# Half-size dense jobs and value products in TensorE's slot schedule of a transformer block

### What is the reference?

```python
x = x + attention(layernorm(x))
x = x + ffn(layernorm(x))
...
q = rope(x @ Wq.T)  # 32 half-heads of size 8; k alike; v: 16 heads of size 16
o1 = softmax(q1 @ k1.T * scale) @ v
o2 = softmax(q2 @ k2.T * scale) @ v
attn = o1 - lam * o2
attn = attn * rsqrt(mean(attn * attn) + EPS) * gamma * (1 - LAMBDA_INIT)
return attn @ Wo.T
...
g = silu(x @ w1q.T) * (x @ w3q.T)
return g @ w2q.T
```

### What was edited?

Dense jobs of six kinds (QK, V, OP, A, B, DN) are cut into two parts: the first part runs at the end of the slot before the table's, the second in the table's slot. The bank of each job is no longer taken in turn but by a small allocator that gives the bank that has been free longest. The tables have new places. The first value chunk of a quad is done whole in slot 0; the other three are cut into two column halves, one in each of the slots 2 to 7. Two writes and a few GpSimd operations change places. The loop's last iterations run jobs whole, as before. Other jobs (V, OP) are cut in the same way as those shown.

```diff
-PV_SLOTS = (0, 2, 4, 6)
 TILES = 16 * QUADS
 S_BANKS = [n % 3 for n in range(TILES - 1)] + [1]
 
...
-X1T_AT = (7, 8)
-QK_AT = (9, 11, 13, 15)
-AT_AT = (18, 19)
-OP_AT = (21, 23)
-X2T_AT = (31, 33)
-A_AT = (35, 39, 43, 47, 53, 59)
-B_AT = (37, 41, 45, 51, 55, 61)
-DN_AT = (3, 4, 5, 6)
-V_AT = (29, 62)
+X1T_AT = (8, 9)
+QK_AT = (12, 14, 16, 18)
+AT_AT = (19, 20)
+OP_AT = (23, 25)
+X2T_AT = (31, 32)
+A_AT = (37, 41, 45, 49, 53, 57)
+B_AT = (39, 44, 47, 52, 55, 60)
+DN_AT = (1, 3, 5, 7)
+V_AT = (28, 30)
 LN1_AT = (1, 3, 4)
-LN2_AT = (23, 27, 28)
-ROPE_AT = {13: (0, 6), 18: (6, 11), 20: (11, 14), 24: (14, 16)}
-CAST_AT = {18: (0, 1), 24: (2, 3)}
+LN2_AT = (25, 28, 28)
+ROPE_AT = {16: (0, 6), 22: (6, 11), 30: (11, 14), 37: (14, 16)}
+CAST_AT = {21: (0, 1), 36: (2, 3)}
...
-ORDER = [job for t in sorted(JOBS) for job in JOBS[t]]
-BANK = {job[1:]: n % 2 for n, job in enumerate(ORDER)}
+IN_TWO = ("QK", "V", "OP", "A", "B", "DN")
+BUSY = {"AT": 2, "X2T": 2, "A": 2}
+
+
+def pieces_at(t, i):
+
+    if i >= B:
+        return [job + (part,) for job in jobs_at(t, i) for part in range(2)]
+    first = [job + (0,) for job in jobs_at(t + 1, i) if job[1] in IN_TWO]
+    return ([job + (0,) for job in jobs_at(t, i) if job[1] not in IN_TWO] + [job + (1,) for job in jobs_at(t, i)] + first)
+
+
+def _banks():
+
+    bank, free = {}, [0, 0]
+    for t in range(8 * QUADS):
+        for _, name, n, part in pieces_at(t, 0):
+            if part == 0:
+                end = t + (name in IN_TWO)
+                bank[name, n] = min(range(2), key=lambda x: free[x])
+                assert free[bank[name, n]] <= t, (name, n, t)
+                free[bank[name, n]] = end + BUSY.get(name, 1)
+    return bank
+
+
+BANK = _banks()
...
                     if pre:
                         if k == 2:
                             write_parts(0, i + 1)
-                        if k == 3:
+                        if k == 4:
                             write_parts(1, i + 1)
-                        if k == 4:
                             for q in range(4):
                                 load_stack(i + 1, q)
                         if k == 5:
...
-            def values(b, q, c):
+            def values(b, q, c, half):
+
                 pe.wait_ge(exp_done, 128 * b + 16 * q + 4 * c + 4)
                 if q == 0 and c == 0:
                     pe.wait_ge(pre_used, NPRE * b + NPRE)
                 if c == 0:
                     wait(pe, o_copied, 8 * b + q)
+                cols = slice(0, T) if c == 0 else slice(half * (T // 2), half * (T // 2) + T // 2)
                 for slot in range(4):
                     head = 2 * q + slot // 2
-                    mm = pe.matmul(o_bank[32 * slot:32 * slot + VD + 1, :], v_sb[:, b % 2, c, head, :],
-                                   probs[:, q % 2, c, slot, :], start=(c == 0), stop=(c == NT - 1))
-                mm.then_inc(pv_done, 1)
+                    mm = pe.matmul(o_bank[32 * slot:32 * slot + VD + 1, cols], v_sb[:, b % 2, c, head, :],
+                                   probs[:, q % 2, c, slot, cols], start=(c == 0),
+                                   stop=(c == NT - 1 and half == 1))
+                if c == 0 or half == 1:
+                    mm.then_inc(pv_done, 1)
 
...
-            def dense(name, n, b):
-                d = take_bank(name, n, b)
+            def dense(name, n, b, part=None):
+
+                if part != 1:
+                    taken[name, n] = take_bank(name, n, b)
+                d = taken[name, n]
+                halves = range(2) if part is None else (part,)
+                if name not in IN_TWO and part == 1:
+                    return
...
                 elif name == "QK":
-                    pe.wait_ge(pre_used, NPRE * b + QK_READY)
-                    for c in range(EC):
+                    if part != 1:
+                        pe.wait_ge(pre_used, NPRE * b + QK_READY)
+                    for c in halves:
                         for w, a in PASSES:
                             mm = pe.matmul(d[:, :], wqk_parts[:, w, c, n, :], xhT[:, a, c, :],
                                            start=(c == 0 and (w, a) == PASSES[0]), stop=(c == EC - 1 and (w, a) == PASSES[-1]))
-                    mm.then_inc(pre_ready, 1)
+                    if part != 0:
+                        mm.then_inc(pre_ready, 1)
...
                 elif name in "AB":
-                    pe.wait_ge(post_used, NPOST * b + POST_USED["X2T", 1] + 1)
-                    for c in range(EC):
-                        for part in range(2):
+                    if part != 1:
+                        pe.wait_ge(post_used, NPOST * b + POST_USED["X2T", 1] + 1)
+                    for c in halves:
+                        for a in range(2):
                             mm = pe.matmul(d[0:HB, :], t13[:, "AB".index(name), c, n * HB:n * HB + HB],
-                                           x2T[:, part, c, :], start=(c == 0 and part == 0),
-                                           stop=(c == EC - 1 and part == 1))
-                    mm.then_inc(post_ready, 1)
+                                           x2T[:, a, c, :], start=(c == 0 and a == 0),
+                                           stop=(c == EC - 1 and a == 1))
+                    if part != 0:
+                        mm.then_inc(post_ready, 1)
                 elif name == "DN":
-                    for m in range(NB):
+                    for m in (h * NB // 2 + j for h in halves for j in range(NB // 2)):
                         if n == 0:
                             pe.wait_ge(glo_done, NB * b + m + 1)
-                        for part in range(2):
-                            mm = pe.matmul(d[:, 0:E], gT[:, part, m, n * P:n * P + P], t2[:, m, :],
-                                           start=(m == 0 and part == 0), stop=(m == NB - 1 and part == 1))
-                    mm.then_inc(down_ready, 1)
+                        for a in range(2):
+                            mm = pe.matmul(d[:, 0:E], gT[:, a, m, n * P:n * P + P], t2[:, m, :],
+                                           start=(m == 0 and a == 0), stop=(m == NB - 1 and a == 1))
+                    if part != 0:
+                        mm.then_inc(down_ready, 1)
 
...
+                    value_quad = (i, k - 1) if k else (i - 1, QUADS - 1)
+                    has_values = att if k else post
                     if att:
                         transposed_scores(i, k, m)
-                    if m in PV_SLOTS and (att if k else post):
-                        values(*((i, k - 1) if k else (i - 1, QUADS - 1)), PV_SLOTS.index(m))
-                    for cat, name, n in jobs_at(t, i):
+                    if m != 1 and has_values:
+                        values(*value_quad, m // 2, m % 2)
+                    for cat, name, n, part in pieces_at(t, i):
                         if runs(cat, name, n, att, pre, post, down):
                             b, q = job_batch(cat, name, n, i)
-                            dense(name, q, b)
+                            dense(name, q, b, part)
 
...
-                    if t % 8 == 5 and (att if k >= 2 else post):
-                        out_normalise(*job_batch("att", "OT", k, i))
                     if pre and t == LN1_AT[2]:
                         layer_norm(0, x_pre, x1n, i + 1)
                     if pre and t in ROPE_AT:
                         rope_ops(i + 1, *ROPE_AT[t])
                     if post and t == LN2_AT[2]:
                         layer_norm(1, x2, x2n, i - 1)
+                    if t % 8 == 5 and (att if k >= 2 else post):
+                        out_normalise(*job_batch("att", "OT", k, i))
```

More of the change, by code:

```diff
@@ L110 @@
 LAST_JOBS = {}
-for _t, _jobs in JOBS.items():
+for _t, _jobs in sorted(JOBS.items()):
     for _cat, _name, _n in _jobs:
@@ L465, in _ @@
             last_on_bank = {}
+            taken = {}
             def take_bank(name, n, b):
@@ L537, in dense @@
                                            start=(c == 0 and (w, a) == PASSES[0]), stop=(c == EC - 1 and (w, a) == PASSES[-1]))
-                    mm.then_inc(pre_ready, 1)
+                    if part != 0:
+                        mm.then_inc(pre_ready, 1)
                 elif name == "V":
-                    for t in range(2 * n, 2 * n + 2):
+                    for t in (2 * n + h for h in halves):
                         for c in range(EC):
@@ L560, in dense @@
                 elif name == "OP":
-                    pe.wait_ge(post_used, NPOST * b + POST_USED["AT", 1] + 1)
-                    for t in range(2 * n, 2 * n + 2):
+                    if part != 1:
+                        pe.wait_ge(post_used, NPOST * b + POST_USED["AT", 1] + 1)
+                    for t in (2 * n + h for h in halves):
                         for c in range(EC):
```

### What does the profiler show before the change?

One profiled execution on the slowest core, in us unless ns is written; L12 is line 12 of the kernel. 1 busy time (PEld: TensorE's weight loads), 2 busy tenths in 40 slices (PEclk: granted clock), 3 DMA queues, 4 the chain that ended last, 5 costly groups with the idle time before them and its releaser, 6 DMA issues. The chain is left out here.

```text
span 1038.9 us, 18247 instructions
## 1 busy us (share of the span) xinstructions
PE 907.7 (87%) x6150; PEld 334.3 (32%) x6150; DVE 874.6 (84%) x1658; ACT 729.9 (70%) x1379; POOL 605.2 (58%) x1110
## 2 busy tenths in 40 slices
PE   4289988889998899989998899989999899989957
PEld 2112222233342333433342333433343333333334
DVE  4997788889988899889988999889987999899224
ACT  2116787778877788678877788678867888778703
POOL 1103854587556855586657854686657855355642
PEclk9656799999999999999999999999999999999978
DMA  5310121102020112002020112002020111000000
GB/s 185 119 44 2 40 75 42 32 32 73 22 62 23 62 52 73 21 32 72 22 83 22 43 52 73 22 32 73 22 82 32 37 48 52 22 3 2 21 21 21
DMA packets 41918, 47.93 MB, mean 46 GB/s; under 512 B 3894, under 2 KB 34402, under 8 KB 41826
## 3 DMA queue, kind: packets, MB, share of 16 engines
q1 hardware_dynamic: 41826, 46.76, 14.1%
HBM read 29.45 MB, written 17.30 MB: 45 GB/s over the span
## 5 line engine op out<-in xcount | busy, mean ns | idle before, releaser
L777 DVE TENSOR_REDUCE row_max<-s 128x1 f32<-128x512 f32 x1024 | 649.4, 682 | 59.3 <-PE s L507 56.2
L647 ACT ACTIVATE probs<-st 128x512 f32<-128x512 f32 x1024 | 556.3, 598 | 150.0 <-PE st L495 143.0
L507 PE MATMUL s<-k_stack,q_stack 32*128 32x512 f16 x1024 | 263.1, 400 | 46.0 <-DVE row_max L777 44.4
L495 PE MATMUL st<-q_stack,k_stack 32*128 32x512 f16 x1024 | 274.2, 394 | 6.7 <-ACT probs L647 0.4
L518 PE MATMUL o_bank<-probs,v_sb 128*17 128x512 f32 x2048 | 277.9, 616 | 0.7 <-ACT o_sb L670 0.7
L507 PEld LDWEIGHTS s<-k_stack,q_stack 32*128 32x128 f16 x1024 | 62.4, 91 | 321.3 <-DVE row_max L777 240.6
L1124 POOL TENSOR_TENSOR o_rms<-o_ms,minus_half 128x8 f32<-128x8 f32 x64 | 106.5, 1663 | 5.0
L1139 POOL TENSOR_TENSOR gT<-x1n,gT 114x512 f16<-114x512 f32 x48 | 55.6, 1158 | 74.4 <-ACT gT L710 74.4
L1105 POOL TENSOR_SCALAR o_mul<-o_scaled,neg_lam 128x128 f32<-128x128 f32 x64 | 39.1, 611 | 99.9 <-DVE o_scaled L803 99.8
L576 PE MATMUL d<-x2T,t 128*114 128x512 f16 x336 | 89.5, 389 | 6.3 <-DVE x2T L840 6.3
L495 PEld LDWEIGHTS st<-q_stack,k_stack 32*128 32x128 f16 x1024 | 70.4, 91 | 69.9 <-ACT probs L647 61.2
(11 more groups left out here) (133 smaller groups left out, 1037.6 us busy)
## 6 DMA issues: line engine op xcount, KB each, us to landing
q_stack<-stack_q SPq DMA_DIRECT2D x64, 128.0 KB, 2.2
k_stack<-stack_k SPq DMA_DIRECT2D x64, 128.0 KB, 2.3
x_pre<-in_x SPq DMA_DIRECT2D x8, 512.0 KB, 4.0
stack_q<-parts SPq DMA_DIRECT2D x8, 512.0 KB, 2.7
stack_k<-parts SPq DMA_DIRECT2D x8, 512.0 KB, 3.2
q_stack<-max_rows SPq DMA_DIRECT2D x256, 2.0 KB
x_res<-in_x SPq DMA_DIRECT2D x8, 512.0 KB, 3.9
out<-x SPq DMA_DIRECT2D x8, 512.0 KB, 2.9
```

What stands on the lines that cost most here:

```text
L495: pe.matmul(st_bank[j][:, :], k_stack[rows, q, chunk * P:chunk * P + P], q_stack[rows, q, :], start=True, stop=True).then_inc(st_ready, 1)
L507: pe.matmul(s_bank[S_BANKS[n]][:, :], q_stack[rows, q, tile * P:tile * P + P], k_stack[rows, q, :], start=True, stop=True).then_inc(s_read ...
L647: act.activation(probs[:, q % 2, chunk, 2 * pair + j, :], st_bank[j][:, :], ACT.Exp, scale=exp_unit).then_inc(exp_done, 1)
L777: dve.tensor_reduce(row_max[:, q % 2, m // 2, max_slot(m, j):max_slot(m, j) + 1], s_bank[S_BANKS[16 * q + 2 * m + j]][:, :], AX.X, ALU.max ...
```

### How long did it take before?

| what | before |
|---|---|
| time, median of 3 runs (lowest to highest) | 1038.72 us (1037.06 to 1042.44) |
| profiled execution: time, span | 1040.77 us, 1038.9 us |
| TensorE busy | 907.7 us, 87% of the span |
| VectorE busy | 874.6 us, 84% |
| ScalarE busy | 729.9 us, 70% |
| GpSimd busy | 605.2 us, 58% |

### What happened to the run time?

The edit cost 5.4% of the run time.

| kernel | median, us | lowest to highest | runs | to the kernel before, 95% interval |
|---|---|---|---|---|
| before | 1040.58 | 1037.06 to 1042.48 | 4 | |
| changed | 1099.15 | 1087.46 to 1101.20 | 4 | 1.0544 [1.0462, 1.0625] |

A forecast was written before the change was run, and what follows sets the result against it. VectorE was taken as the bound, with 10.8 us idle per batch. Recovering 5 us and giving back 1.5 us left 3.5 us net, 23 us over six and a half batches: 1016 us, range 990 to 1046.

The forecast's parts named there:

- the copy in slot 7 gives back 1.5 us a batch: In slot 7 ScalarE waits to copy the last value half before its exponentials: 1.5 us per batch given back.
- a slot with a whole chunk or a whole six-matmul job keeps the next scores back: On TensorE, whole value chunks or six-matmul projections delay the next score pair; halving recovers 5 of 7.7 us per batch.
- the attention transpose loses its 1.26 us stall behind the copy of the maxima: On TensorE, the transpose no longer takes the bank of the maxima just before its copy, a 1.26 us stall.
- a cut costs about 0.10 us: On TensorE, 24 value and 24 job cuts per batch, 0.10 us each, 5 us, mostly in idle or waiting time.
- The strongest way to the other side: Cuts cost 0.17 us, slot-7 copy stalls transposed scores; TensorE bounds at 113 us a batch; 1058 us; slower over 0.5%: 0.24.
- The batch was taken as 110 us: From 170 to 830 us the kernel was said to repeat one batch every 110 us.
- the stages before 170 us as hardly changed: The stages before 170 us, like the tail after 940 us, were claimed to hardly change.

### Why was the prediction wrong?

The main cause: the change lets the value products of a quad end in slot 7, while ScalarE's order has the copy of their sum at the head of slot 7, ahead of that slot's exponentials. The copy waited about 1.1 us in every quad, 74.6 us in the whole kernel, and the time grew by as much: with the copy put behind the two exponentials, and nothing else touched, the changed kernel took 1022.9 us and no longer 1099.2, and the copy's wait fell to 4.6 us. The same edit in the kernel before, where the values end in slot 6, brought no gain (1042.7 us against 1039.4).

- **That the copy in slot 7 gives back 1.5 us a batch: this is the step that failed, the term of the sum that was mis-sized.** The hand-over was seen, but it measured 9.4 us a batch (123.8 us against 114.4), over six times the estimate, for which no working was given. The wait goes round a ring: the copy waits for TensorE's last half, the exponentials stand behind the copy, the transposed pair of the next slot needs the banks that these free, and in TensorE's order the next score pair stands behind the transposed pair. Each quad goes round the ring once, and with two banks for transposed scores there is nothing to run ahead on: 1.1 us of waiting became 1.3 us more in slot 0 of each quad, and TensorE's idle time before transposed scores grew from 0.4 to 37.2 us. ScalarE is 66% busy, and that share does not show it. The Trainium skill, page "Perfetto Trace Analysis", section "Tensor Engine Instruction (MATMUL, LD_WEIGHTS)", calls ScalarE's and VectorE's queues strictly first in, first out; for ScalarE the trace here agrees: exponentials whose inputs were there by 517.2 us started at 518.34, behind a copy that had waited 1.06 us for its own.
- **That a slot with a whole chunk or a whole six-matmul job keeps the next scores back, so that halving them wins 5 of 7.7 us a batch: too large, and halving is shown to win much only where both kinds are halved.** The kernel before had most jobs in odd slots and its chunks in the even ones, 1.57 us from score pair to score pair in one such stretch. Value halves alone took the kernel before from about 1040 to 1066 us even with slot 7 left free. Job halves with whole chunks at the new places took 1071.4 us, and whole jobs with whole chunks there 1081.7. Both halved, with the copy out of the way, took 1022.9 us: 59 us better than both whole at the same places, but the new places had cost 41 us of that. Against the kernel before a batch went from 116.0 to 114.4 us, a gain of 1.6 us where the sum has 5, and even that need not be the halving's: the change also removed the stall of the next point.
- **That the attention transpose loses its 1.26 us stall behind the copy of the maxima: right.** The kernel before had it in six batches, 7.6 us together, and the changed kernel in none. It was worth more than its length: in each of the five batches between 190 and 750 us the kernel before ran the 4.6 us behind it at a granted clock of 0.63 or 0.64, some 1.7 us of full-speed work lost (an estimate, 0.37 x 4.6). Stall and clock together come to up to 3 us a batch, more than the 1.6 us won. No run removed the stall alone, so how the gain divides stays open.
- **That a cut costs about 0.10 us, and that most of it falls into idle time, so that the sum leaves it out: a little low, but harmless.** A value chunk in two halves takes 0.14 us more than whole. But counting cuts does not tell the time: with the copy behind the exponentials, leaving the A and B jobs uncut saved 12 cuts a batch and made the kernel 9.7 us slower (1032.6 us).
- **The strongest way to the other side was named rightly in one half and priced too low.** It had the copy stalling the transposed scores in every quad and cuts at 0.17 us each, at 113 us a batch and 1058 us. The stall is the measured mechanism; the price of the cuts is not. The batch took 123.8 us.
- **The batch was taken as 110 us, from a window of that length, and the stages before 170 us as hardly changed.** From cast to cast it is 116.0 us. By this the gain was counted on too short a batch; it is small beside the first step. And with the copy out of the way the first batch took 99.7 us, before the change 110.3, which is more than half of the 18 us that this kernel wins.

Left open: how much of the 76 us is the clock's. In the two profiles the granted clock is 0.935 over 1099.3 us and 0.958 over 1020.7 us, which at most is 0.065 x 1099.3 - 0.042 x 1020.7 = 28.6 us of work. It is not most of it: one run of the changed kernel, at 0.950, took 1087.5 us, still 65 us above the kernel with the copy behind (0.955 to 0.958). No run changed the clock alone. Left open as well: why the halves in slots 2 to 7 beat those in slots 1 to 6 by 15.6 us once the copy is out of the way. The slots are more even (2.20 us in slot 0, 1.44 in slot 1 and 1.75 in slot 7, against 2.73, 1.94 and 1.20), which fits, but it was not tried apart.

### What carries over to other kernels?

When work moves to a later slot, follow what consumes it on the other engines, in their program order: a consumer placed to find its input ready becomes a wait, and everything behind it in that queue waits too. Price such a wait by going round the whole ring back to the bound engine; where buffers hold only a slot's work, take its full length as a price to be reckoned with, whatever the busy share of the engine in between. Here 70 us less of waiting was worth 76 us; in the kernel before with value halves and whole jobs, 65 us less of the same wait was worth 37 us. Before cutting lumps, look at the distances between the starts of the work that feeds the bound engine: lumps that already alternate are fairly even, and cutting only one kind made them uneven.

### What was not expected of the hardware?

Short stalls of TensorE were followed by a lower clock, but only some of them. In the changed kernel TensorE stood idle before the first transposed scores of all 36 quads between 190 and 750 us. Of the ten stalls of 0.97 or 0.98 us, five were followed by a stretch at a granted clock of 0.50 or 0.51; of the 26 shorter ones (0.21 to 0.71 us), one; in the 3.2 us behind that one, at 0.51, TensorE was busy all the time (3.20 of 3.20 us). In the kernel before, all five stalls of 1.26 or 1.27 us in that time were. What decides it was not tried. And cuts within one PSUM accumulation are cheap: 0.14 us for four column groups of fp32 products, 2 x 0.57 - 1.00 = 0.14 us for an A job with other matmuls in between.
